# A decoder's context attention: key heads on the diagonal of a wide tile, scores with all 128 rows

### What does this kernel compute?

```python
x = x + L0_attn(layernorm(x))           # 32 heads of 8, causal
# context attention, 8 key heads for 32 query heads:
q = layernorm(x).reshape(B, S, 32, 8)
k = v = ctx_512.reshape(B, S, 8, 8)     # repeated 4 times along the heads
p = softmax(q @ k.T / sqrt(8))
x = x + (p @ v).reshape(B, S, 256)
x = x + moe0(layernorm(x))              # then layer 1
```

### What does the change do?

The keys of the context attention are copied after their turn into a tile `kdiag` of 128 rows by 512 columns for each half of the key heads: head r of a half stands in rows 32r and up of columns 128r to 128r + 127, and the rest is zero, written once. A score step for the maxima is now two matmuls with all 128 rows by 512 columns, with the queries of four heads as weights; the transposed scores are two matmuls with a 128 x 128 block of `kdiag` as weights. The two maximum columns of the queries are zeroed ahead of the norm. The split of the keys, their turn and the copy of the values move from the norm step to just behind the last score step of the first attention; the copy after the turn becomes four of 32 rows on ScalarE.

```diff
+FIRST, SECOND = attention_steps(L0), attention_steps(X0)
+FIRST.insert(FIRST.index(("s", L0, 3)) + 1, ("kq", X0, 0))
+SECOND.remove(("kq", X0, 0))
...
+        kdiag = [flat(w)[:, 0:1024].rearrange("p (h n) -> p h n", h=2) for w in (wh0, wl0)]
...
# ScalarE, kq
+                    if a is X0 and n == 0:
+                        for r in range(4):
+                            lo, hi = 32 * r, 32 * r + 32
+                            last = copy(kdiag[u][lo:hi, :, 128 * r:128 * r + 128],
+                                        PC[u][lo:hi, 0:256].rearrange("p (h t) -> p h t", h=2))
+                        last.then_inc(sg_["kq_sb"], 1)
+                        return
...
# TensorE, kq
-                    if n == 0:
-                        s.wait(pe, "qkv_sb", p, 2 if a is X0 else 1)
+                    if n == 0 or a is X0 and n == 1:
+                        s.wait(pe, "qkv_sb", p, 2 + n if a is X0 else 1)
...
# TensorE, s
+                    if a is X0:
+                        for j, dst in enumerate((PA[u], PB[u])):
+                            pe.matmul(dst[:], qT[u][:, 2 * n + j, :], kdiag[u][:, n // 2, :], start=True, stop=True) \
+                                .then_inc(sg_["s_ps"], 1)
+                        return
...
# TensorE, st
-                        if a.shared:
+                        if a is X0:
+                            for dst, (half, row) in zip((PA[u], PB[u]), pair):
+                                pe.matmul(dst[:].rearrange("p (g t) -> p g t", g=4), kdiag[u][:, half, 128 * row:128 * row + 128],
+                                          qT[u][:, 4 * half:4 * half + 4, :], start=True, stop=True).then_inc(sg_["st_ps"], 1)
+                        elif a.shared:
...
# DVE, norm and kq
-                    cb = heads(at(ctxt, u, p), 8)
-                    chain(split(kpadx[u], cb, 8, 8, (0, 16), 8))
-                    chain(dve.tensor_copy(vc[u][:, :, 0:8], cb))
+                    dve.memset(qpad[u][:, :, X0.top:X0.top + 2], 0.0)
                     chain(dve.tensor_scalar(xn[u][:], *norm(s, u, p, 2)))
...
+                elif what == "kq" and a is X0 and n == 0:
+                    cb = heads(at(ctxt, u, p), 8)
+                    dve.tensor_copy(vc[u][:, :, 0:8], cb)
+                    split(kpadx[u], cb, 8, 8, (0, 16), 8).then_inc(stream[u]["qkv_sb"], 1)
```

More of the change, by code:

```diff
@@ L107, in wait @@
         eng.wait_ge(self.sem[name], p * self.per[name] + (self.base.get(name, 0) + k))
-PER_A = dict(stats=3, rstd=3, xn=2, xnt_ps=2, xnt_sb=2, qkv_ps=1, qkv_sb=2, kq_ps=L0.banks + X0.banks,
+PER_A = dict(stats=3, rstd=3, xn=2, xnt_ps=2, xnt_sb=2, qkv_ps=1, qkv_sb=3, kq_ps=L0.banks + X0.banks,
              kq_sb=L0.banks + X0.banks, s_ps=16, s_max=16, top=4, q2_ps=4, q2_sb=4, st_ps=16, st_exp=16, pv_ps=32,
@@ L134 @@
 A_HEAD = [("prenorm",)]
-A_STEPS = [("turn", 0), ("qkv", L0), *attention_steps(L0), ("out", 0), ("proj", 0), ("norm", X0),
-           *attention_steps(X0), ("xout",), ("rnorm",), ("turn", 1), ("logits",), ("choose",), ("prenorm",),
+FIRST, SECOND = attention_steps(L0), attention_steps(X0)
+FIRST.insert(FIRST.index(("s", L0, 3)) + 1, ("kq", X0, 0))
+SECOND.remove(("kq", X0, 0))
+A_STEPS = [("turn", 0), ("qkv", L0), *FIRST, ("out", 0), ("proj", 0), ("norm", X0),
+           *SECOND, ("xout",), ("rnorm",), ("turn", 1), ("logits",), ("choose",), ("prenorm",),
            ("place",), ("weigh",), *[("scatter", j) for j in range(TOP0)]]
@@ L1227, in maxima @@
                 s[u].wait(dve, "s_ps", p, off["s"] + 2 * n + 2)
-                for bank_, (half, row) in zip((PA[u], PB[u]), a.jobs[2 * n:2 * n + 2]):
-                    m = dve.tensor_reduce(nm[:, 4 * half:4 * half + 4, row], bank_[:].rearrange("p (g t) -> p g t", g=4),
+                for j, (bank_, (half, row)) in enumerate(zip((PA[u], PB[u]), a.jobs[2 * n:2 * n + 2])):
+                    m = dve.tensor_reduce(nm[:, 2 * n + j, :] if a is X0 else nm[:, 4 * half:4 * half + 4, row], bank_[:].rearrange("p (g t) -> p g t", g=4),
                                           AX.X, ALU.max, negate=True)
@@ L1277, in _ @@
                 chain(dve.memset(kvr[u][:, C:C + 1], 1.0))
+                chain(dve.memset(kdiag[u].bitcast(F32), 0.0))
             chain(dve.memset(dw[:, :, E1:NF], 1.0))
```

### Where does the old version spend its time?

One profiled execution on the slowest core, in us unless ns is written; L12 is line 12 of the kernel. 1 busy time (PEld: TensorE's weight loads), 2 busy tenths in 40 slices (PEclk: granted clock), 3 DMA queues, 4 the chain that ended last, 5 costly groups with the idle time before them and its releaser, 6 DMA issues.

```text
span 1704.6 us, 22361 instructions
## 1 busy us (share of the span) xinstructions
PE 1358.1 (80%) x7972; PEld 998.5 (59%) x7972; DVE 670.1 (39%) x1713; ACT 407.8 (24%) x785; POOL 420.7 (25%) x494
## 2 busy tenths in 40 slices
PE   2978788688788377644898889887987899799998
PEld 1545455455455256532676568656865776577776
DVE  3024544544544244432443343434434431344443
ACT  1422323223223122211211211121112210333332
POOL 0000220220220544431242023302320220044443
PEclk9967675766666599975897697769967895799999
DMA  6400000000000187740000000000000000223230
GB/s 173 108 1 1 4 4 0 3 3 3 3 1 4 50 234 231 234 146 22 4 22 26 1 4 22 25 1 4 26 22 27 1 1 0 96 87 95 85 94 25
DMA packets 65732, 80.74 MB, mean 47 GB/s; under 512 B 15155, under 2 KB 54005, under 8 KB 65669
## 3 DMA queue, kind: packets, MB, share of 16 engines
q1 hardware_dynamic: 57476, 63.01, 12.1%
q0 software_dynamic: 8192, 16.82, 3.7%
HBM read 69.18 MB, written 10.62 MB: 47 GB/s over the span
## 4 chain that ended last, share of the span: by engine, by line
PE 56%; DVE 13%; issue 12%; POOL 7%; DMA 5%; ACT 3%; SPq 2%; DVEq 0%; POOLq 0%; ACTq 0%
PE bank L1149 9%; PE bank L1161 4%; POOL karea L625 4%; DMA wdn<-in_L_ffn_down_proj 4%; PE bank L834 4%; PE bank L864 4%; DVE nmx L1229 3%; PE bank L1074 3%; PE bank L1061 3%; PE bank L848 2%; PE bank L1102 2%; PE bank L1124 2%; PE bank L1099 2%; PE bank L1085 2%; PE bank L911 2%
## 5 line engine op out<-in xcount | busy, mean ns | idle before, releaser
L553 POOL TENSOR_TENSOR var<-mv,eps 128x1 f32<-128x1 f32 x48 | 9.0, 188 | 692.5 <-DVE mv L1211 669.6
L1229 DVE TENSOR_REDUCE nmx<-bank 128x4 f32<-128x512 f32 x160 | 103.1, 686 | 133.3 <-PE bank L864 132.6
L625 POOL TENSOR_TENSOR karea<-karea 96x512 f32<-96x512 f32 x64 | 82.3, 1304 | 256.3 <-DVE karea L1420 256.3
L1074 PE MATMUL bank<-xnT,wqc 128*96 128x128 f32 x1024 | 142.2, 299 | 0.0
L1074 PEld LDWEIGHTS bank<-xnT,wqc 128*96 128x96 f32 x1024 | 131.5, 183 | 7.6 <-issue 5.0
L1008 PE MATMUL bank<-area 128*96 128x128 f32 x512 | 71.7, 285 | 41.1 <-DMA wdn<-in_L_ffn_down_proj 41.0
L1061 PE MATMUL bank<-karea,wqk 96*64 96x128 f32 x512 | 67.6, 288 | 33.6 <-POOL karea L625 33.6
L864 PEld LDWEIGHTS bank<-kT,qT 26*128 26x128 f32 (+1 forms) x640 | 64.4, 278 | 49.9 <-issue 31.8
L1420 DVE TENSOR_TENSOR karea<-bank,cosq 96x512 f32<-96x512 f32 x64 | 43.9, 686 | 121.9 <-PE bank L1061 61.6
L1008 PEld LDWEIGHTS bank<-area 128*96 128x96 f32 x512 | 60.4, 168 | 50.0 <-DMA wdn<-in_L_ffn_down_proj 49.5
L864 PE MATMUL bank<-kT,qT 26*128 26x128 f32 (+1 forms) x640 | 78.3, 383 | 11.1 <-DVE nmx L1229 5.6
(11 more groups left out here) (266 smaller groups left out, 2639.0 us busy)
## 6 DMA issues: line engine op xcount, KB each, us to landing
area<-in_w_gu SPq DMA_DIRECT2D x64, 192.0 KB, 3.4
yrows<-ye SPq DMA_DIRECT2D x64, 128.0 KB, 3.3
karea<-dwrows SPq DMA_DIRECT2D x16, 512.0 KB, 5.1
wdn<-in_L_ffn_down_proj SPq DMA_DIRECT2D x64, 96.0 KB, 3.6
area<-in_w_gu SPq DMA_DIRECT2D x5, 704.0 KB, 7.0
weff<-dwrows SPq DMA_DIRECT2D x16, 192.0 KB, 5.7
yg<-in_w_gu SPq DMA_DIRECT2D x4, 704.0 KB, 5.6
yg<-in_wq_x SPq DMA_DIRECT2D x8, 256.0 KB, 2.7
```

The lines of the kernel that those rows point to most:

```text
L625: pool.tensor_tensor(rp[u][:, 2 * k], rp[u][:, 2 * k], rp[u][:, 2 * k + 1], ALU.add) \
L1074: last = pe.matmul((PA, PB)[half][u][0:HQ, 128 * h:128 * h + 128], wqc[:, c, lo:lo + HQ], xnT[u][:, c, :], start=(c == 0), stop=(c == KC - 1))
L1229: m = dve.tensor_reduce(nm[:, 4 * half:4 * half + 4, row], bank_[:].rearrange("p (g t) -> p g t", g=4), AX.X, ALU.max, negate=True)
```

### How long did it take before?

| what | before |
|---|---|
| time, median of 3 runs | 1712.0 us (1711.34 to 1712.05) |
| the profiled execution | 1706.5 us, span 1704.6 us |
| TensorE matmul busy | 1358.1 us, 80% of the span, 7972 instructions |
| DVE busy | 670.1 us, 39% |
| ACT busy | 407.8 us, 24% |
| chain that ended last | PE 56%, DVE 13%, issue 12%, POOL 7%, DMA 5%, ACT 3% |

### What was predicted before the run?

TensorE, shared by two streams, was taken to bound the touched phase; step gains and losses summed near zero, and 7 us for a higher clock decided: 1704 us, range 1684 to 1720.

### What happened to the run time?

New time over old: 1.0088, so slower.

The changed kernel takes 1726.8 us (1722.4 to 1733.8, 6 runs) against 1712.8 us (1711.3 to 1714.4, 6 runs) in the same session: a ratio of 1.0088, 95% interval 1.0062 to 1.0113. It is slower by about 14 us, above the forecast range. Of all executions told of here one, of the run with the order alone, fell into a slower state at a lower granted clock (1765.6 us, clock 0.76 against 0.78 and 0.79 of its fellows), and its time is left out.

A forecast was written before the change was run, and what follows sets the result against it.

The forecast's parts named there:

- the sum: The prediction's priced gains and losses of the touched steps, put near zero before the clock was counted.
- Scores for the maxima give back 2.5 us: Maxima score steps: two full matmuls at 1.03 us replace eight strips at 1.11 us, 0.08 x 32 steps returned.
- Transposed scores cost 0.24 us a step: Transposed score steps: two full matmuls at 1.03 us replace side-by-side strips at 0.79 us; about 5 us lost in all.
- The norm's chain returns 4 to 5 us: Norm step: DVE loses key split and value copy, so 4 to 5 of TensorE's 10.5 us wait return.
- 3 us for the early turn's wait: First attention: the moved key turn waits for DVE's split behind the last maxima, costing 3 us.
- the four copies on ScalarE would hide: After the key turn: the four small copies on ACT were claimed to hide, with no cost counted.
- 7 us for the clock: Second attention: denser full-row scores keep TensorE's clock up somewhat more often, gaining 7 us.
- The strongest way to the other side: Clock stays; TensorE pays for lost side-by-side strips and 1 us wait every batch: 1718 us; slower overall given 0.24.

The follow-up runs named there:

- the run with the order alone: Kernel before with the changed kernel's step lists, early key-turn step empty, its work done at the norm: 1740.4 us against 1711.2 us, ratio 1.0174.

### Why was the prediction wrong?

- **The main cause was not in the sum.** The prediction priced the touched steps and left all others where they stood. But the merge of the two streams is computed from the lists, and a step added to the first attention moves the cut of the loop (the place in the list up to which stream 0 runs ahead of it) one step back, so that stream 0's head start over stream 1 is one step shorter. Moving that cut by one step in the kernel before, and nothing else, took it from 1709.0 to 1738.1 us (ratio 1.0146, 1.0089 to 1.0202). Putting it back in the changed kernel, and nothing else, gave 1712.9 us (ratio to before 1.0036) in place of 1.0088, and took the iteration from 119.46 to 116.04 us, against 116.02 us before. So the change is slower mainly because of the cut; with the old order of all steps the same work took 1705.1 us against 1711.2, ratio 0.9967.
- **Where the time is.** In the changed kernel against before, TensorE's busy time in an iteration fell by 2.7 us and its idle time grew by 6.2 us. Most of these 6.2 us are not the cut's: with the cut put back the idle time was 27.7 us, against 28.2 us after and 22.0 us before, but the busy time was 5.7 us below that of before and paid for it. Of the cut's own 3.4 us in the changed kernel, 3.0 us are busy time of the same 618 matmuls (91.31 against 88.30 us, at a clock of 0.70 against 0.72), and 0.4 us idle. In the kernel before, where the cut alone costs 6.9 us an iteration, 5.6 us are idle and 1.4 us busy time, at 0.65 against 0.66. A wait that showed in the trace was not the price: moving five steps so that the wait for the output fell from 2.3 to 0.7 us gave 1727.7 us, ratio 1.0095, with 4 us more of waiting for maxima. Why the shorter head start lowers the clock in one kernel and lengthens the waits in the other stays open.
- **"Scores for the maxima give back 2.5 us": mis-sized, and of the other sign.** The price of two full matmuls, 1.03 us, was taken from the causal mask, which is bf16. Two of rounded fp32 took 1.22 us at the lower clock, against 1.11 us for the eight strips: 0.11 us a step lost in place of 0.08 gained. The weight loads differ too: a load of 128 columns had a median of 290 and 333 ns for the matmuls on the two wide tiles, and of 100 and 106 ns for the two masks; that the loads make the difference was not tested alone. The strips' loads of 26 rows took 181 to 333 ns, those of 128 rows 186 to 338 ns, so the number of rows didn't matter. The Trainium skill says the same in "TensorE: Matmul & The Clock Gate", section "LDWEIGHTS (loading the stationary operand)".
- **"Transposed scores cost 0.24 us a step": right way, too small.** Two full matmuls took 1.22 us against 0.79 us for two strips at the lower clock (0.43 more), 0.73 against 0.49 at the higher. That strips on different rows run side by side is what the Trainium skill states in the same page, "Part 3: Packing small matmuls — row/col tiling"; the 0.79 against 1.22 us agrees.
- **"The norm's chain returns 4 to 5 us": did not come.** TensorE's wait for it grew from 2.6 to 4.0 us an iteration. DVE does less there, but other steps now stand between. With the wide tile and the early turn both kept and the steps in the old order, that wait fell over the whole phase from 11.5 to 6.3 us: the forecast 4 to 5 us of waiting, where the other steps stay in place. What that is in time was not measured by itself.
- **"3 us for the early turn's wait": too small.** TensorE waited 8.9 us for it over eight batches, and 19.6 us with the cut put back. That the four copies on ScalarE would hide was right: no wait of TensorE for them shows in the changed kernel.
- **"7 us for the clock": right way, but it did not become time.** The full rows raised it: the wide tile alone, with the steps in the old order, went from 0.66 to 0.69 and its busy time from 94.0 to 92.1 us an iteration in spite of dearer matmuls, about 7.6 us in four pairs of batches (an estimate, four times 1.9). But that alone moved the time by nothing (1712.7 against 1711.2 us, ratio 1.0006): idle time grew by as much.
- **The strongest way to the other side** was named as lost side-by-side strips and a wait of 1 us in every batch, with the clock as it was. Both costs are there (8.9 us over eight batches is 1.1 us), but the wide tile alone was no slower, and strips with the early turn in the new order were slower still (1738.2 us, ratio 1.0156). So they are not what decided.

### What carries over to other kernels?

Where a program computes its order from lists (a merge of streams, a cut at a share of the length), a step that moves is two changes: its work, and the place of every other step. Print the merged order of before and after, look at the first step of the loop, and try the work in the old order and the new order without the work before judging either. A wait at the head of the list is not a price until it is taken out: here it turned up at another step nearly in full (4 us, from 2.8 to 6.8).

### What had not been expected

- The cut of a loop between two streams, one step earlier with the same work, cost 29 us of 1709 (1738.1 us) in the kernel before, and about 14 us in the changed one (1712.9 with the cut put back, 1726.8 us without).
- The dearer full-row scores were paid back in TensorE's busy time, at a higher clock. In the new order they even gained: with strips and the early turn the iteration took 122.83 us at a clock of 0.64, with full rows 119.46 us at 0.70.
- The clock and the busy share did not go together: 0.66 with TensorE busy for 94.0 of 116.0 us, 0.70 with 91.3 of 119.5 us. One list of steps ran an iteration of one execution in 119.35 us at 0.70 and the next in 122.96 us at 0.65, with about 28 us idle in both.
- The part behind the touched phase, the same code in all, took from 1135 us (before) to 1154 us by profile. The longest was that of the wide tile and the early turn in the old order; behind the kernel with the cut alone it was 1146.6 us. A wait of TensorE of 22.0 us for rows gathered for the experts stands in the longest and in that of before alike, so it does not part them, and no run here tells what does.
